# Float32r lookups for five of the twelve one-hot tables, one head load, and table loads five ahead

## The edit

Five of the 1000-row tables, at positions 1, 3, 5, 7 and 9 of the lookup order, are looked up with two float32r terms: ScalarE copies the table to float32r, VectorE subtracts that copy from the table to make the second term, and TensorE adds two chains of products, with a float32r one-hot matrix, into one bank. Their result is one float32 copy. The order of the tables is mixed so that four of the 1250-row tables lie between them. Copies of the high half and of the float32 results move from VectorE to ScalarE. The gather indices and the row numbers of the first three tables come in one load on the sync queue, already repeated for all partitions, while table 0 is issued by ScalarE's queue. Table loads run five ahead in six buffers (before: three ahead, a buffer each). The byte and one-hot buffers go from three to two of each kind, the warming products from 14 to 11, and each gather waits for one of 31 chains in place of one of 36.

```diff
--- before.py
+++ after.py
@@ -16,28 +16,57 @@
 
 NO = 12
-ONEHOT_TABLES = sorted(range(FIELDS), key=lambda f: VOCABS[f])[:NO]
+BY_SIZE = sorted(range(FIELDS), key=lambda f: VOCABS[f])
+SMALLEST = [f for f in BY_SIZE if VOCABS[f] == VOCABS[BY_SIZE[0]]]
+NEXT = BY_SIZE[len(SMALLEST):NO]
+
+ONEHOT_TABLES = [SMALLEST[0]]
+for _small, _next in zip(SMALLEST[1:], NEXT):
+    ONEHOT_TABLES += [_small, _next]
+ONEHOT_TABLES += SMALLEST[1 + len(NEXT):]
+HALVED = [n % 2 == 1 and n < NO - 1 for n in range(NO)]
 GATHER_TABLES = [f for f in range(FIELDS) if f not in ONEHOT_TABLES]
 NG = len(GATHER_TABLES)
 
 CHUNKS = [-(-VOCABS[f] // P) for f in ONEHOT_TABLES]
 NARROW, WIDE = min(CHUNKS), max(CHUNKS)
-IDS_PARTS = [(0, 1), (1, 3), (3, 6), (6, NO)]
-BYTES = 3
-ONEHOTS = 3
+
+FIRST_IDS = 3
+IDS_PARTS = [(FIRST_IDS, 6), (6, NO)]
+
+TABLES = 6
+BYTES = ONEHOTS = HALVES = 2
+MADE_AHEAD = 3
+CHAINS = [2 if halved else 3 for halved in HALVED]
 
 TURNS = [3, 4, 6, 7, 9, 11]
 
 AHEAD = 3
 
-TABLES_AHEAD = 3
-
-def thirds_before(gather):
-    return max(0, gather - AHEAD) * 7 // 5
-
-WARM_FIRST, WARM_GRAM = 14, 4
+TABLES_AHEAD = 5
+
+def chains_before(gather):
+    return max(0, gather - AHEAD) * 6 // 5
+
+def chains_until(n, chain):
+    return sum(CHAINS[:n]) + chain + 1
+
+def place(n):
+
+    return HALVED[:n].count(HALVED[n])
...
+def same_kind_back(n, buffers):
+
+    same = [m for m in range(n) if HALVED[m] == HALVED[n]]
+    return same[-buffers] if len(same) >= buffers else None
+
+WARM_FIRST, WARM_GRAM = 11, 4
...
         rows = [sb(f"rows{t}", [P, ROWS_IN, D]) for t in range(TILES)]
-        idx = sb("idx", [P, TILES * NG], I32)
+        ids_head = sb("ids_head", [P, TILES * NG + FIRST_IDS * MC // 2], I32)
         ET = sb("ET", [P, MC // BLOCK, SLOTS, BLOCK])
-        table = [sb(f"table{n}", [P, CHUNKS[n] * D]) for n in range(NO)]
+        table_buffers = [sb(f"table{k}", [P, WIDE * D]) for k in range(TABLES)]
+        table = [table_buffers[n % TABLES][:, 0:CHUNKS[n] * D] for n in range(NO)]
+        half0 = [sb(f"half0_{k}", [P, NARROW * D], F32R) for k in range(HALVES)]
+        half1 = [sb(f"half1_{k}", [P, NARROW * D], F32R) for k in range(HALVES)]
+        onehot_halves = [sb(f"onehot_halves{k}", [P, NARROW, MC], F32R) for k in range(HALVES)]
         byte0 = [sb(f"byte0_{k}", [P, WIDE * D], BF16) for k in range(BYTES)]
         byte1 = [sb(f"byte1_{k}", [P, WIDE * D], BF16) for k in range(BYTES)]
         onehot = [sb(f"onehot{k}", [P, WIDE, MC], BF16) for k in range(ONEHOTS)]
-        ids_b = sb("ids_b", [P, NO, MC], I16)
...
+        table_byte = [t.bitcast(U8).rearrange("p (x b) -> p b x", b=4) for t in table]
+        idx = ids_head[:, 0:TILES * NG]
+        ids_head_b = ids_head[:, TILES * NG:].bitcast(I16)
+        ids_of = [ids_head_b[:, n * MC:(n + 1) * MC] for n in range(FIRST_IDS)] \
+            + [ids_b[:, n - FIRST_IDS, :] for n in range(FIRST_IDS, NO)]
...
 
         def load_ids(queue, k):
             first, end = IDS_PARTS[k]
-            queue.dma_start(ids_b[:, first:end, :], ids_onehot[first:end, :].partition_broadcast(P)) \
+            queue.dma_start(ids_b[:, first - FIRST_IDS:end - FIRST_IDS, :], ids_onehot[first:end, :].partition_broadcast(P)) \
                  .then_inc(ids_loaded[k], 16)
+
+        def load_table(queue, n):
+            queue.dma_start(table[n], tables[ONEHOT_TABLES[n]].rearrange("(p q) d -> p (q d)", q=CHUNKS[n])) \
+                 .then_inc(table_loaded[n], 16)
 
         block = ctx.enter_context(nc.Block())
 
         @block.sync
         def _(sp):
-            sp.dma_start(idx[:, :], ids_gather).then_inc(idx_loaded, 16)
-
-            def load_table(n):
-                sp.dma_start(table[n][:, :], tables[ONEHOT_TABLES[n]].rearrange("(p q) d -> p (q d)", q=CHUNKS[n])) \
-                  .then_inc(table_loaded[n], 16)
-
-            load_table(0)
-            load_table(1)
-            load_ids(sp, 2)
-            load_table(2)
-            load_ids(sp, 3)
+            sp.dma_start(ids_head[:, :], ids_first).then_inc(head_loaded, 16)
+
+            load_table(sp, 1)
             for t in range(TILES):
                 sp.dma_start(rows[t][:, 0, :], dense[t, :, :]).then_inc(dense_loaded, 16)
+            load_ids(sp, 0)
+            load_table(sp, 2)
+            load_ids(sp, 1)
             for n in range(3, NO):
                 if n > TABLES_AHEAD:
-                    sp.wait_ge(looked_up, n - TABLES_AHEAD)
-                load_table(n)
+
+                    sp.wait_ge(chain_done, chains_until(n - TABLES_AHEAD - 1, CHAINS[n - TABLES_AHEAD - 1] - 1))
+                load_table(sp, n)
             for dst, src in ((w3s, w3), (b1s, b1), (b2s, b2)):
                 sp.dma_start(dst[:, :], src).then_inc(small_loaded, 16)
             sp.dma_start(wd2[:, :, :], w_dense).then_inc(wd_loaded, 16)
@@ -213,16 +250,11 @@
             pool.affine_select(out=ident[:, :], in_=ident[:, :], compare_op=ALU.not_equal, fill=1.0,
                                base=0, pattern=[[-1, P]], channel_multiplier=1).then_inc(ident_made, 1)
             pool.iota(narrow_row[:, :, :], [[1, NARROW], [0, MC]], 0, NARROW).then_inc(narrow_made, 1)
-            pool.wait_ge(idx_loaded, 16)
+            pool.wait_ge(head_loaded, 16)
             for t in range(TILES):
                 for n, f in enumerate(GATHER_TABLES):
-                    done, more = divmod(thirds_before(t * NG + n), 3)
-                    if more == 1:
-                        pool.wait_ge(looked_up_high, done + 1)
-                    elif more == 2:
-                        pool.wait_ge(looked_up_middle, done + 1)
-                    elif done > 0:
-                        pool.wait_ge(looked_up, done)
+                    if chains_before(t * NG + n) > 0:
+                        pool.wait_ge(chain_done, chains_before(t * NG + n))
                     pool.indirect_dma_start(
                         out=rows[t][:, 1 + n, :], out_offset=None, in_=tables[f],
                         in_offset=bass.IndirectOffsetOnAxis(ap=idx[:, t * NG + n:t * NG + n + 1], axis=0),
@@ -249,19 +281,30 @@
             def lookup(n):
                 out_high, out_low = HIGH[n % 2], LOW[n % 2]
                 if n >= 2:
-                    pe.wait_ge(lookup_copied, 2 * (n - 1))
+                    pe.wait_ge(high_copied, n - 1)
+                    pe.wait_ge(low_copied, HALVED[:n - 1].count(False))
+                k, q_last = place(n), CHUNKS[n] - 1
+                pe.wait_ge(onehot_made, n + 1)
+                if HALVED[n]:
+                    for h, half in enumerate((half0, half1)):
+                        pe.wait_ge(half0_made if h == 0 else half1_made, k + 1)
+                        for q in range(CHUNKS[n]):
+                            last = pe.matmul(out_high, half[k % HALVES][:, q * D:(q + 1) * D],
+                                             onehot_halves[k % HALVES][:, q, :],
+                                             start=(h == 0 and q == 0), stop=(h == 1 and q == q_last))
+                        last.then_inc(chain_done, 1)
+                    return
                 pe.wait_ge(table_loaded[n], 16)
-                pe.wait_ge(onehot_made, n + 1)
                 for q in range(CHUNKS[n]):
-                    last = pe.matmul(out_high, table_high[n][:, q * D:(q + 1) * D], onehot[n % ONEHOTS][:, q, :],
-                                     start=(q == 0), stop=(q == CHUNKS[n] - 1))
-                last.then_inc(looked_up_high, 1)
-                for k, byte in enumerate((byte1, byte0)):
-                    pe.wait_ge(bytes_made, 2 * n + k + 1)
+                    last = pe.matmul(out_high, table_high[n][:, q * D:(q + 1) * D], onehot[k % ONEHOTS][:, q, :],
+                                     start=(q == 0), stop=(q == q_last))
+                last.then_inc(chain_done, 1)
+                for b, byte in enumerate((byte1, byte0)):
+                    pe.wait_ge(bytes_made, 2 * k + b + 1)
                     for q in range(CHUNKS[n]):
-                        last = pe.matmul(out_low, byte[n % BYTES][:, q * D:(q + 1) * D], onehot[n % ONEHOTS][:, q, :],
-                                         start=(k == 0 and q == 0), stop=(k == 1 and q == CHUNKS[n] - 1))
-                    last.then_inc(looked_up_middle if k == 0 else looked_up, 1)
+                        last = pe.matmul(out_low, byte[k % BYTES][:, q * D:(q + 1) * D], onehot[k % ONEHOTS][:, q, :],
+                                         start=(b == 0 and q == 0), stop=(b == 1 and q == q_last))
+                    last.then_inc(chain_done, 1)
 
             def keep_warm(products, out_bank):
                 for _ in range(products):
@@ -270,7 +313,8 @@
             def dot_products(u, b):
 
                 if b == 0:
-                    pe.wait_ge(lookup_copied, 2 * NO)
+                    pe.wait_ge(high_copied, NO)
+                    pe.wait_ge(low_copied, HALVED.count(False))
```

(88 more changed lines are left out.)

## The program it belongs to

```python
e = stack([tbl_f[ids[:, f]] for f in range(26)], axis=1)     # 2048 x 26 x 128, float32
combined = concatenate([dense_features[:, None, :], e], axis=1)           # 27 vectors
interactions = einsum('bnd,bmd->bnm', combined, combined)
z = concatenate([dense_features, interactions[:, TRIU_I, TRIU_J]], axis=1)
h = concatenate([z, dense_features], axis=1)
h = maximum(h @ W_top1 + b_top1, 0)     # 512
h = maximum(h @ W_top2 + b_top2, 0)     # 256
y = h @ W_top3
```

## Baseline

| | |
|---|---|
| time, median of 3 runs | 84.63 us (84.53 to 85.79) |
| profiled execution | 84.53 us; span of its slowest core 83.0 us, of the others 76.2 to 81.5 us |
| PE busy | 69.7 us (84%) |
| DVE busy | 35.4 us (43%) |
| ACT busy | 35.2 us (42%) |
| DMA bytes | 11.58 MB; share of the 16 engines 0.96 from 7 to 12 us, 0.98 from 12 to 20, 0.67 from 20 to 30, 0.76 from 30 to 40, 0.89 from 40 to 50 |
| PE busy by stretch | 6.32 of 8 us from 12 to 20; 9.83 of 10 from 20 to 30; 7.31 of 10 from 30 to 40; 10.00 of 10 from 40 to 50 |
| granted TensorE clock | 0.83 from 30 to 40 us, otherwise 0.99 or 1.00 |

### Its profile

How to read it: one execution, slowest core, us unless ns; L and a number is a source line. 1 busy time by engine, 2 the same in 40 slices (tenths; PEclk the granted TensorE clock), 3 DMA queues, 4 the chain that set the end, 5 groups by cost and what they waited for, 6 DMA issues and landing times.

```text
span 83.0 us, 2450 instructions; the slowest of 8 cores (76.2 to 83.0 us)
## 1 busy us (share of the span) xinstructions
PE 69.7 (84%) x996; PEld 61.4 (74%) x996; DVE 35.4 (43%) x56; ACT 35.2 (42%) x45; POOL 33.4 (40%) x36
## 2 busy tenths in 40 slices
PE   0998499956999994299999999969579979899981
PEld 0997388834698892268898899769569879799860
DVE  3242933996208998301949224040065208511110
ACT  0990598403958984089978302000022103311211
POOL 5708875278745887874472844400000000000000
PEclk9999999999999999957999999999999999999999
DMA  0358999999943698981688997200000000000000
GB/s 0 53 116 273 336 300 207 241 269 318 338 154 87 192 268 318 273 262 40 128 253 165 256 346 280 71 2 8 0 8 8 0 8 0 0 8 0 0 0 0
DMA packets 4511, 11.58 MB, mean 140 GB/s; under 512 B 1362, under 2 KB 2004, under 8 KB 4500
## 3 DMA queue, kind: packets, MB, share of 16 engines
q1 hardware_dynamic: 3316, 9.39, 37.3%
q0 software_dynamic: 896, 1.84, 9.8%
q10 hardware_dynamic: 288, 0.20, 1.1%
HBM read 11.42 MB, written 0.00 MB: 138 GB/s over the span
## 4 chain that ended last, share of the span: by engine, by line
PE 59%; DMA 23%; SPq 7%; issue 6%; ACT 1%; DVE 1%; ACTq 0%; DVEq 0%; POOLq 0%
DMA table<-tbl 15%; PE gram_banks L280 11%; PE gram_banks L262 11%; DMA rows<-tbl,idx 8%; PE lk_odd L262 7%; PE gram_banks L256 7%; PE lk_even L256 4%; PE gram_banks L304 3%; SPq L183 3%; PE gram_banks L320 2%; PE tr_odd L246 2%; SPq L173 2%; PE lk_even L304 2%; PE lk_odd L304 2%; SPq L192 1%
## 5 line engine op out<-in xcount | busy, mean ns | idle before, releaser
L226 POOL DMA_INDIRECT rows<-tbl,idx x28 | 30.8, 1100 | 18.5 <-issue 5.8
L384 ACT ACTIVATE byte<-table 128x1024 bf16<-128x1024 uint8 (+1 forms) x12 | 13.5, 1128 | 9.0 <-DMA table<-tbl 8.8
L386 ACT CAST byte<-table 128x1024 bf16<-128x1024 uint8 (+1 forms) x12 | 13.2, 1102 | 0.0
L262 PE MATMUL gram_banks<-onehot,byte 128*128 128x256 bf16 x104 | 13.1, 281 | 0.1
L262 PE MATMUL lk_odd<-onehot,byte 128*128 128x256 bf16 x104 | 12.4, 273 | 0.0
L262 PEld LDWEIGHTS gram_banks<-onehot,byte 128*128 128x128 bf16 x104 | 10.3, 101 | 2.3 <-issue 0.6
L280 PE MATMUL gram_banks<-ET 128*32 128x27 f32 x512 | 9.6, 227 | 2.7 <-issue 1.5
L280 PEld LDWEIGHTS gram_banks<-ET 128*32 128x32 f32 x512 | 9.0, 160 | 3.6 <-issue 3.4
L462 DVE TENSOR_TENSOR onehot<-narrow_row,ids_b 128x2048 bf16<-128x2048 int16 x8 | 9.7, 1222 | 4.5 <-DMA ids_b<-ids_onehot 4.5
L262 PEld LDWEIGHTS lk_odd<-onehot,byte 128*128 128x128 bf16 x104 | 10.0, 98 | 1.6 <-issue 0.4
L375 ACT COPY ET<-tr_odd 128x512 f32<-128x512 f32 (+1 forms) x4 | 2.1, 533 | 19.2 <-PE tr_odd L246 17.8
(11 more groups left out here) (64 smaller groups left out, 62.9 us busy)
## 6 DMA issues: line engine op xcount, KB each, us to landing
table<-tbl SPq DMA_DIRECT2D x8, 512.0 KB
table<-tbl SPq DMA_DIRECT2D x4, 640.0 KB, 6.3
wp<-w_pairs SPq DMA_DIRECT2D x1, 768.0 KB
wd<-w_dense SPq DMA_DIRECT2D x1, 512.0 KB
w2s<-w SPq DMA_DIRECT2D x1, 512.0 KB
rows<-tbl,idx POOLq DMA_INDIRECT x28
ids_b<-ids_onehot SPq DMA_DIRECT2D x1, 384.0 KB
ids_b<-ids_onehot SPq DMA_DIRECT2D x1, 192.0 KB
```

The lines of the kernel that those rows point to most:

```text
L226: pool.indirect_dma_start(out=rows[t][:, 1 + n, :], out_offset=None, in_=tables[f], in_offset=bass.IndirectOffsetOnAxis(ap=idx[:, t * NG + ...
L262: last = pe.matmul(out_low, byte[n % BYTES][:, q * D:(q + 1) * D], onehot[n % ONEHOTS][:, q, :], start=(k == 0 and q == 0), stop=(k == 1 a ...
L384: act.activation(byte1[n % BYTES][:, 0:entries], table_byte[n][:, 1, :], ACT.Copy, scale=256.0) \
L386: act.copy(byte0[n % BYTES][:, 0:entries], table_byte[n][:, 0, :]).then_inc(bytes_made, 1)
```

## Expected

TensorE was taken as busy nearly throughout from 9 to 54 us, with DMA the limit early on. 84.6 - 4.4 - 1 + 1 + 1, and about 1 us back from shorter DMA stalls, gave 80.2 us, range 77.5 to 83.5.

## Measured

The kernel now needs 8.7% more time.

The changed kernel takes 93.03 us (median of 14 runs, 90.83 to 95.33) against 84.74 us before (14 runs, 83.42 to 86.11), where 80.2 us was forecast. Most executions are slow ones, in which one die's cores take longer at a lower clock or the time lies well above the fastest; the ratio of the fast ones (two of the 14 after) is 1.087, with a 95% interval of 1.063 to 1.112. The kernel is slower: its fastest run is 4.7 us above the slowest one before.

The account below looks back on a forecast made before the run.

Parts of the forecast that it names:

- VectorE's added work: Lookup stage: one-hot in float32 about 2.2 us instead of 1.22, second term 1.2 to 1.3; VectorE takes back about 1 us.
- The wait for rows: Lookups: TensorE's wait for gathered rows, 6.57 us for one group, should remain, as deeper loads keep the queues full.
- The saving on TensorE: Lookups: two one-pass float32r chains about 1.75 us against 0.87 + 1.75 in three chains; five tables save 4.4 us.
- From the dot products on, nothing changes: Stage from the dot products to the end: no change in time expected.
- Two terms for the loads: Table 3 still lands near 19 us, its terms in sequence cost about 1 us; shorter DMA stalls later return about 1.
- The first lookup: Start of the lookups, waiting for table 0 until 9.28 us: should start about 1 us earlier.
- the strongest way to the other side: Split tables: float32r needs more passes or weight loads show; two passes make a table 3.5 us, the time about 89.

## Looking back

### Why the prediction was wrong

The forecast was 80.2 us, faster; the kernel took 93.03 us against 84.74. The main cause is the split of five tables. With all twelve tables looked up by three bf16 chains and three buffers of each kind again, and the rest of the change kept, the kernel took 87.61 us: 5.4 of the 8.3 us. The cores of the die that ended earlier then ended at 79.0 us on average, as before the change (78.9), where with the split they end at 86.2. The split costs in two ways that the forecast lacked. VectorE's float32r comparisons hold up the gathers of GpSimd, which take 40.0 us a core with the split, 34.0 without it and 31.4 before; and a shorter instruction stream of TensorE brings pauses into the dot products: the last stage grew by 2.4 us, and 44 instruction records put back ahead of it took 2.2 of them away. What having two buffers in place of three costs isn't separated from the split.

- **VectorE's added work was counted only on VectorE.** The forecast let the float32r comparison and the second term cost VectorE about 1 us of pace. Their durations were right (2.28 us against 2.2 forecast, 1.23 us against 1.2 to 1.3). What was missed is GpSimd, which issues 28 gathers beside them. A gather took 2.26 us in the median when it started inside a float32r comparison, and 0.94 us beside an idle VectorE, and each held gather ended 0.81 to 0.99 us after the VectorE operation did. Over its 0.94 us, gathers lost 6.9 us a core inside float32r comparisons and 6.1 us inside bf16 ones, where before they lost 5.0 us, all of it inside bf16 ones. GpSimd's busy time rose from 34.0 to 42.6 us. It also started 1.5 us later (7.9 us, before 6.4), as its indices now come with the larger head load. So it fell behind the chains that were meant to pace it: its idle time between gathers, beyond 0.27 us each, fell from 4.4 to 1.5 us a core, and TensorE's waits for rows rose from 1.85 to 4.80 us. In the kernel before, five repeated comparisons alone made a gather inside them take 1.91 us. Fills of the same length left it at 0.94 us, but for one gather a core at the first fill (3.4 to 4.6 us). The kernel took 86.89 us with the comparisons and 85.17 with the fills, against 84.31, in ranges that overlap; the cores of the die that ended earlier ended at 81.5, 79.9 and 78.9 us. The Trainium skill, on the page "SBUF — State Buffer", section "SBUF: two separate sides", states that VectorE and GpSimd share a port pair under an exclusive lock, held for the whole instruction, and that a VectorE operation in a two-port mode, or one with two SBUF inputs against a GpSimd operation that reads SBUF, takes it; by that rule the trace agrees for the comparisons, 2.26 us against 0.94. The one gather a core that was held at a fill, an operation that reads nothing, stays unexplained.
- **The wait for rows was expected to remain as it was.** It grew, and it is the limit behind the others: with ScalarE's first copy moved ahead, a wait of 3.4 us a core went, the waits for rows rose to 7.26 us, and the time was 92.10 us. The rows were not longer on their way (5.7 us from issue to landing before, 5.0 after); the 20th gather was issued at 44.4 us and not at 36.5. With table loads three ahead in place of five the kernel still took 91.73 us, with 5.94 us of waits for rows.
- **The saving on TensorE was mis-sized.** A split table was to cost TensorE 1.75 us, as sixteen bf16 products do. Its sixteen products take 1.99 us (core 0, from 45.11 to 47.10 us below), 124 ns each where bf16 has 109. Five tables save 3.1 us and not 4.4. That they need one pass and hide their weight loads was right.

```profile
45.11 2.15 PE L292 MATMUL gram_banks<-onehot_halves,half 128*128 128x256 f32 x16
47.10 1.05 PE L299 MATMUL lk_even<-onehot,table 128*128 128x256 bf16 x8
```

- **A new wait was not seen.** The copy of the first lookup's high half went to ScalarE, behind the byte copies of the third table, which wait for its load. TensorE waited 3.4 us a core for it before the third lookup, with the table there since 13.8 us. These five lines are from the timeline of the slowest core:

```profile
13.80 1.27 ACT L432 ACTIVATE byte<-table 128x1280 bf16<-128x1280 uint8 x1 [4.46 <-DMA table<-tbl]
16.12 0.44 ACT L442 CAST ET<-lk_even 128x256 bf16<-128x256 f32 x1
17.02 1.50 PE L299 MATMUL lk_even<-onehot,table 128*128 128x256 bf16 x10 [4.28 <-ACT ET L442]
18.32 3.81 PE L305 MATMUL lk_odd<-onehot,byte 128*128 128x256 bf16 x20
26.95 2.35 PE L305 MATMUL lk_odd<-onehot,byte 128*128 128x256 bf16 x20
```

- **Waits cost more than their length.** The last two of these lines are the same twenty products: 3.81 us right after the wait, where the profile shows a granted clock of 0.5, the lower level of 1.2 GHz, and 2.35 us later. The stage of the lookups grew by 5.8 us. The waits (2.95 us more for rows, 3.58 us more for others) less the 3.1 us saved explain 3.4. The clock accounts for about the rest: one minus the granted clock, summed over that stage, gives 1.1 us lost a core before and 3.6 us after, an estimate that counts all of the time at the lower level as busy.
- **"From the dot products on, nothing changes" failed.** That stage went from 27.6 to 30.1 us, and TensorE's pauses inside the dot products, with nothing to wait for, from 1.1 to 3.0 us a core. The change took 46 records of products, each with its weight load, from the instruction stream ahead. With 22 tiny float32 products (44 records) put back into an idle stretch, the first pause moved by exactly 44 records on every core, so that it kept its place behind record 562 of the whole stream. A second pause, behind record 685 on every core, went. The stage took 27.9 us and the kernel 90.93 us. Why that second pause went isn't shown. The Trainium skill, on the page "Runtime: NRT & Kernel Launch", section "Instruction fetch mechanics", states that instructions are fetched in blocks of 16 KiB, 256 instructions each, and that crossing a block is mostly hidden. The spacing agrees: from the first pause of the slowest core to the second lie 123 records and from there to the third 126, each with a weight load, so 246 and 252 instructions without the waits. That it is hidden doesn't hold here, if these are the crossings, where a weight load and its product together take 17 ns: the pauses are 1.04, 1.62 and 0.51 us.
- **Two terms for the loads had little to act on.** About 1 us was to be lost early behind the load of table 3 and about 1 us won back later from shorter DMA stalls. TensorE waited 0.39 us a core for tables before and not at all after. The two terms cancelled in the sum.
- **What held.** The first lookup started 0.9 us earlier (about 1 forecast), and the strongest way to the other side, float32r products in more than one pass, was not what happened: they took 124 ns each. The slowdown came by another way.

Without the split the kernel is still 3.1 us slower than before. That part sits on one die of each chip, as pauses of TensorE with no wait to explain them, 2 to 6.5 us a core, and has no shown cause. Without the split, loads three ahead (89.63 us), the old table order (89.99 us) and ScalarE's first copy moved ahead (89.87 us) didn't bring it back; the larger head load, the shared table buffers and the copies given to ScalarE weren't undone.

### What to carry to other kernels

Before work is given to VectorE in a kernel that gathers through GpSimd, look at the gathers' durations beside VectorE's rows: if gathers take 0.94 us alone and 2 us beside a comparison, and end a fixed 0.8 us after it, they are held by it, and the gathers may be the next limit. Add up what they lose per core before you call VectorE's time free. When a copy moves to another engine, look at what stands ahead of it in that engine's order, a load above all; and judge the removal of a wait by what the next wait in line takes back. A stage of very short TensorE instructions can change its time when the number of instructions ahead of it changes, so compare stage by stage before a difference is put down to the edit.

### What the runs showed that was not expected

- Float32r products of 256 columns took 124 ns each at full clock, against 109 ns in bf16: 14% more.
- A comparison of int16 inputs took 1.22 us with bf16 output and 2.28 us with float32r output, for the same 2048 entries a partition.
- A gather held by a comparison ends 0.81 to 0.99 us after it, however early it started: 105 gathers of the kernel after. Beside VectorE's copies out of TensorE's results it isn't held.
- The first pause in the dot products keeps its place in the instruction stream, behind record 562, when 44 records are put ahead: 1.04 us on the slowest core, 0.86 us on the same core then. The 1.62 us pause behind record 685 went.
- Fills are not wholly harmless: on every core one gather was held through the first fill and the comparison behind it, for 3.39 to 4.62 us.
- Without the split, one die ended at 79.0 us and the other at 84.4 us, from TensorE pauses of up to 4.4 us a core between products of one chain.
